# A decoder layer on one core: own context ahead of the given one, one of two sums by way of ACT, reciprocals in groups

## What was changed

For a sequence that gives, ACT and DVE now write the own part of the context (`ctx_hl`) ahead of the given part (`given`), each with a count of its own, where the own part came second and one count stood for both; DVE still waits for both of ACT's parts ahead of its own. The sum of the second heads (rows 64 to 127 of `o_ps`) is copied by ACT to a new tile in SBUF, `side`, and added by DVE later in the step (`side_add`); only the first heads' sum is added from PSUM. In later steps `x_add` comes ahead of `context_split_low`. From step 1 on, DVE takes the reciprocals of a step's seven tiles in three groups (0-1, 2-3, 4-6; a group that wraps around the 9 slots is two instructions) in place of seven. `lent_scales` moves from step 1 to step 0.

```diff
--- before.py
+++ after.py
@@ -385,7 +385,8 @@
         rows_a = sb("rows_a", [T, HALF, TOP2, ROW], BF16, room)
     ow.update((p, tile(f"ow{p}", [128, 2, 2, C], F16)) for p in (6, 7))
     pt_hl = tile("pt_hl", [LP, LC, 2, OT], F16)
-    tile("pt_rest", [128, LC * OT - 2 * 2 * C])
+    side = tile("side", [128, C])
+    tile("pt_rest", [128, LC * OT - 2 * 2 * C - C])
     ctx_hl = pairs("ctx_hl", [128, 2, 4, 128], F16)
     given = tile("given", [128, 2, 2, 4, T - OWN], F16)
     tile("ctx_rest", [128, 384])
@@ -529,6 +530,18 @@
     def laid_count(m, q):
         return LAID.index((m, q)) + 1
 
+    def own_count(m, q):
+
+        return 2 * m + q + 1 + sum(2 for b in range(m) if gives(b)) + (q if gives(m) else 0)
+
+    def given_count(m, q):
+
+        return own_count(m, q) + 1
+
+    def added_count(m):
+
+        return m + 1 + sum(1 for b in range(m + 1) if gives(b))
+
     def given_of(x, q):
         return given[:, q, x]
 
@@ -607,7 +620,7 @@
                     sp.dma_start(away, home).then_inc(x_moved, 16)
 
             def return_tokens(half, m):
-                sp.wait_ge(x_added, m + 1)
+                sp.wait_ge(x_added, added_count(m))
                 for z in range(HALF - 1):
                     home, away = lent(half, z)
                     sp.dma_start(home, away).then_inc(x_moved, 16)
@@ -949,7 +962,7 @@
 
                 if n == 0:
                     return
-                wait(pe, xc_low, 2 * (n - 1) + q)
+                wait(pe, xc_low, own_count(n - 1, q) - 1)
                 if n == 1 and q == 0:
                     pe.wait_ge(x1_added, B)
                 if q == 0:
@@ -970,9 +983,9 @@
                 p = pair_of(m, i)
                 if p < EARLY and m == 0:
                     pe.wait_ge(ow_low, p + 1)
-                pe.wait_ge(xc_low, 2 * m + q + 1)
-                if i == 0:
-                    wait(pe, x_added, m)
+                pe.wait_ge(xc_low, own_count(m, q))
+                if i == 0 and m:
+                    pe.wait_ge(x_added, added_count(m - 1))
                 if takes(m) and i % 2 == 0:
                     pe.wait_ge(pieces_laid, laid_count(m, q))
                 rows = 128 if takes(m) else T
@@ -1319,12 +1332,16 @@
                     act.wait_ge(xpv_done, 2 * (n - 1) + q + 1)
                     m, heads = n - 1, c_ps[:, 0:HT].rearrange("p (h t) -> p h t", h=4)
                     own_t = OWN if gives(m) else T
+                    act.activation(ctx_hl[q][:, 0, :, 0:own_t], heads[:, :, 0:own_t], ACT.Copy, scale=1.0 / PSCALE).then_inc(xc_high, 1)
                     if gives(m):
                         if m:
                             act.wait_ge(pieces_laid, laid_count(m - 1, q))
-                        act.activation(given_of(0, q), heads[:, :, OWN:T], ACT.Copy,
-                                       scale=1.0 / PSCALE)
-                    act.activation(ctx_hl[q][:, 0, :, 0:own_t], heads[:, :, 0:own_t], ACT.Copy, scale=1.0 / PSCALE).then_inc(xc_high, 1)
+                        act.activation(given_of(0, q), heads[:, :, OWN:T], ACT.Copy, scale=1.0 / PSCALE).then_inc(xc_high, 1)
+
+            def side_copy(m):
+                if m >= 0 and gives(m):
+                    act.wait_ge(out_done, 4 * m + 4)
+                    act.copy(side[0:OWN, :], o_ps[OWN:2 * OWN, :]).then_inc(x_added, 1)
 
             def exps(n, k):
                 z = slot(n, k)
@@ -1447,6 +1464,7 @@
                     x_query_weights_high(u + 1, 2 * (s - 2))
                 exps(n, 4)
                 x_context_high(n, 0)
+                side_copy(n - 2)
                 context_split_high(n)
                 route_part(INSIDE.get(n, ()))
                 x_probs_high(n, "B", 1)
@@ -1725,14 +1743,14 @@
 
             def x_context_low(n, q):
                 if n:
-                    dve.wait_ge(xc_high, 2 * (n - 1) + q + 1)
+                    dve.wait_ge(xc_high, given_count(n - 1, q) if gives(n - 1) else own_count(n - 1, q))
                     m, heads = n - 1, c_ps[:, 0:HT].rearrange("p (h t) -> p h t", h=4)
                     own_t = OWN if gives(m) else T
-                    if gives(m):
-                        dve.scalar_tensor_tensor(given_of(1, q), heads[:, :, OWN:T],
-                                                 1.0 / PSCALE, given_of(0, q), ALU.mult, ALU.subtract)
                     dve.scalar_tensor_tensor(ctx_hl[q][:, 1, :, 0:own_t], heads[:, :, 0:own_t], 1.0 / PSCALE, ctx_hl[q][:, 0, :, 0:own_t],
                                              ALU.mult, ALU.subtract).then_inc(xc_low, 1)
+                    if gives(m):
+                        dve.scalar_tensor_tensor(given_of(1, q), heads[:, :, OWN:T], 1.0 / PSCALE, given_of(0, q),
+                                                 ALU.mult, ALU.subtract).then_inc(xc_low, 1)
 
             def maxes(n, k):
                 z = slot(n, k)
@@ -1743,6 +1761,15 @@
                 z = slot(n, k)
                 dve.wait_ge(xexp_done, TILES * n + k + 1)
                 dve.reciprocal(erec[:, z:z + 1], esum[:, z:z + 1]).then_inc(xrec_done, 1)
+
+            def recips_of(n, first, last):
+
+                dve.wait_ge(xexp_done, TILES * n + last + 1)
+                z0, count = slot(n, first), last - first + 1
+                fit = min(count, SLOTS - z0)
+                for lo, some in ((z0, fit), (0, count - fit)):
+                    if some:
+                        dve.reciprocal(erec[:, lo:lo + some], esum[:, lo:lo + some]).then_inc(xrec_done, some)
 
             def weights_low(n, place):
 
@@ -1760,14 +1787,20 @@
                     dve.wait_ge(x_moved, 16 * 2 * (HALF - 1))
                 if m == HALF * SHARED_TURNS:
                     dve.wait_ge(x_moved, 16 * 4 * (HALF - 1))
-                if gives(m):
-                    xb = x_all[0:OWN, b, :]
-                    own.link(add(xb, o_ps[0:OWN, :], back[0:OWN, b:b + 1], xb, ALU.mult, ALU.add))
-                    add(xb, o_ps[OWN:2 * OWN, :], back[0:OWN, b:b + 1], xb, ALU.mult, ALU.add).then_inc(x_added, 1)
-                else:
-                    rows = 128 if takes(m) else T
-                    xb = x_all[0:rows, b, :]
-                    add(xb, o_ps[0:rows, :], back[0:rows, b:b + 1], xb, ALU.mult, ALU.add).then_inc(x_added, 1)
+                if m % HALF == 0 and m:
+                    dve.wait_ge(dve_chain, own.base + own.n)
+                rows = OWN if gives(m) else 128 if takes(m) else T
+                xb = x_all[0:rows, b, :]
+                add(xb, o_ps[0:rows, :], back[0:rows, b:b + 1], xb, ALU.mult, ALU.add).then_inc(x_added, 1)
+
+            def side_add(m):
+
+                if m >= 0 and gives(m):
+                    b = batch(m)
+                    dve.wait_ge(x_added, added_count(m))
+                    dve.scalar_tensor_tensor(x_all[0:OWN, b, :], side[0:OWN, :], back[0:OWN, b:b + 1], x_all[0:OWN, b, :],
+                                             ALU.mult, ALU.add).then_inc(dve_chain, 1)
+                    own.n += 1
 
             def lent_scales():
 
@@ -1788,7 +1821,7 @@
             def norm_stats(m):
 
                 if m >= 0 and m // HALF % OCTS == OCTS - 1 and not gives(m):
-                    dve.wait_ge(x_added, m + 1)
+                    dve.wait_ge(x_added, added_count(m))
                     dve.bn_stats(stats_all[:, batch(m), :], x_sb[:, batch(m), :]).then_inc(dve_chain, 1)
                     own.n += 1
 
@@ -1844,8 +1877,6 @@
 
             def early_part(n):
 
-                if n == 1:
-                    lent_scales()
                 if n == 3:
                     second_normal(B - 2)
                 if n == ROUTED + 3:
@@ -1891,57 +1923,50 @@
                 norm_stats(n - 2)
                 maxes(n, 0)
                 x_context_low(n, 0)
-                recips(n, 0)
                 pair_low(n, 3)
                 x_heads_low(n, 2)
                 maxes(n, 1)
                 maxes(n, 2)
-                recips(n, 1)
+                recips_of(n, 0, 1)
                 probs_low(n, "B", 0)
-                recips(n, 2)
                 x_heads_low(n, 3)
                 maxes(n, 3)
                 probs_low(n, "B", 1)
-                recips(n, 3)
+                recips_of(n, 2, 3)
                 probs_low(n, "B", 2)
                 maxes(n, 4)
                 maxes(n, 5)
-                recips(n, 4)
                 maxes(n, 6)
-                recips(n, 5)
-                recips(n, 6)
+                recips_of(n, 4, 6)
                 x_context_low(n, 1)
 
             def later_step(n):
                 maxes(n, 0)
                 probs_low(n, "A", 0)
                 maxes(n, 1)
-                recips(n, 0)
                 probs_low(n, "A", 1)
                 maxes(n, 2)
-                recips(n, 1)
+                recips_of(n, 0, 1)
                 weights_low(n, "A2")
                 probs_low(n, "A", 2)
                 maxes(n, 3)
-                recips(n, 2)
                 probs_low(n, "B", 0)
```

(13 more changed lines are left out.)

## The computation

```python
def _L0_xattn_ref(hidden_q, kv_c, Wq, w_kc_q, w_kc_kv, W_qr, W_kr, Wo):   # 16 heads
    q_hk = (hidden_q @ Wq.T).reshape(b, s, H, K)
    q_big = jnp.einsum('bshk,hkq->bshq', q_hk, w_kc_q)
    kv_rope = kv_c * cos[None] + _rotate_half(kv_c) * sin[None]
    q_r = jnp.einsum('bshq,hqr->bhsr', q_big, W_qr)
    k_r = jnp.einsum('bld,hdr->bhlr', kv_rope, W_kr)
    attn = jax.nn.softmax(jnp.einsum('bhsr,bhlr->bhsl', q_r, k_r), axis=-1)
    ctx_c = jnp.einsum('bhsl,bld->bhsd', attn, kv_rope)
    ctx_lat = jnp.einsum('bhsd,hkd->bshk', ctx_c, w_kc_kv)
    return ctx_lat.reshape(b, s, H * K) @ Wo.T

x = x + attn(layernorm(x))
x = x + _L0_xattn_ref(layernorm(x), ctx_512, ...)
x = x + moe(layernorm(x))
```

## Where the time went without the edit

| | |
|---|---|
| time, median of 3 runs | 566.76 us (566.15 to 568.26) |
| profiled execution, time | 567.62 us |
| profiled execution, span | 565.8 us |
| PE busy | 530.0 us (94%) |
| DVE busy | 396.7 us (70%) |
| ACT busy | 303.2 us (54%) |
| POOL busy | 279.7 us (49%) |
| 112 reciprocals of 128x1, DVE (L1745) | 17.5 us, 156 ns each |
| mean granted TensorE clock | 0.993 of full |

### Profiler output for the unedited kernel

How to read it: one execution, slowest core, us unless ns; L and a number is a source line. 1 busy time by engine, 2 the same in 40 slices (tenths; PEclk the granted TensorE clock), 3 DMA queues, 4 the chain that set the end, 5 groups by cost and what they waited for, 6 DMA issues and landing times. The chain is left out here.

```text
span 565.8 us, 9746 instructions
## 1 busy us (share of the span) xinstructions
PE 530.0 (94%) x3451; PEld 374.7 (66%) x3451; DVE 396.7 (70%) x911; ACT 303.2 (54%) x698; POOL 279.7 (49%) x358
## 2 busy tenths in 40 slices
PE   5889999999989989999999999999999998999985
PEld 4657766766767656677666776577677766885432
DVE  6575897895676797666876567774576757686763
ACT  3164745636665676646666356674567643522430
POOL 0579644455707548703667125763155534662560
PEclk9999999999999999999999999999999999799999
DMA  8976644777350713232893323243110037227628
GB/s 241 266 267 224 225 139 144 270 211 212 139 190 24 220 39 74 35 106 67 231 228 76 95 77 87 37 76 75 55 60 6 1 137 309 70 69 152 141 86 267
DMA packets 46242, 76.77 MB, mean 136 GB/s; under 512 B 20082, under 2 KB 30100, under 8 KB 45300
## 3 DMA queue, kind: packets, MB, share of 16 engines
q1 hardware_dynamic: 42948, 63.60, 36.2%
q0 software_dynamic: 2224, 10.73, 8.8%
q10 hardware_dynamic: 1024, 1.84, 1.0%
HBM read 57.36 MB, written 28.23 MB: 151 GB/s over the span
## 5 line engine op out<-in xcount | busy, mean ns | idle before, releaser
L2120 POOL TENSOR_TENSOR xprob<-xprob,erec 128x375 f32<-128x375 f32 x112 | 94.6, 850 | 136.3 <-DVE erec L1745 135.6
L1332 ACT ACTIVATE xprob<-s_ps,nmax 128x375 f32<-128x375 f32 x112 | 64.1, 573 | 57.6 <-DVE nmax L1740 55.5
L1740 DVE TENSOR_REDUCE nmax<-s_ps 128x1 f32<-128x375 f32 x112 | 59.6, 538 | 0.3 <-PE s_ps L64 0.3
L2113 POOL TENSOR_TENSOR prob<-prob,rec 112x1792 f32<-112x1792 f32 x8 | 25.5, 3185 | 51.5 <-DVE rec L1648 51.3
L62 PE MATMUL s_ps<-kvt,qt_hl 128*128 128x376 f32 x112 | 48.1, 429 | 2.7 <-ACT xprob L1332 2.1
L1723 DVE SCALAR_TENSOR_TENSOR pt_hl<-f_ps,pt_hl 125x384 f16<-125x384 f32 (+1 forms) x62 | 38.1, 615 | 16.8 <-ACT pt_hl L1314 15.5
L62 PE MATMUL k_ps<-ow,ctx_hl 128*128 128x512 f16 (+1 forms) x104 | 39.5, 380 | 1.2 <-issue 0.9
L64 PE MATMUL k_ps<-ow,ctx_hl 128*128 128x512 f16 (+1 forms) x104 | 39.4, 379 | 0.0
L63 PE MATMUL k_ps<-ow,ctx_hl 128*128 128x512 f16 (+1 forms) x104 | 39.4, 379 | 0.0
L64 PE MATMUL s_ps<-kvt,qt_hl 128*128 128x376 f32 x112 | 37.4, 334 | 0.0
L63 PE MATMUL s_ps<-kvt,qt_hl 128*128 128x376 f32 x112 | 37.4, 334 | 0.0
(11 more groups left out here) (383 smaller groups left out, 1489.9 us busy)
## 6 DMA issues: line engine op xcount, KB each, us to landing
w<-w_dram SPq DMA_DIRECT2D x6, 1024.0 KB, 9.8
raw_b<-in_raw SPq DMA_DIRECT2D x8, 640.0 KB, 5.2
raw_m<-in_raw SPq DMA_DIRECT2D x8, 576.0 KB, 4.6
raw_q<-in_raw SPq DMA_DIRECT2D x8, 512.0 KB, 7.2
ow_dram<-bw_sb SPq DMA_DIRECT2D x8, 512.0 KB, 5.8
ow_raw<-ow_dram SPq DMA_DIRECT2D x8, 512.0 KB, 3.3
qw_raw<-aw_dram SPq DMA_DIRECT2D x16, 256.0 KB, 3.1
w_dram<-in_w POOLq DMA_DIRECT2D x8, 512.0 KB, 5.5
```

What stands on the lines that cost most here:

```text
L1332: act.activation(xprob[z][:, 0:L], s_bank(n, k)[:, 0:L], ACT.Exp, bias=nmax[:, z:z + 1], accum_out=esum[:, z:z + 1]).then_inc(xexp_done, 1)
L1740: dve.tensor_reduce(nmax[:, z:z + 1], s_bank(n, k)[:, 0:L], X, ALU.max, negate=True).then_inc(xmax_done, 1)
L2113: pool.tensor_tensor(prob[q][:, :, :, :], prob[q][:, :, :, :], rec[q][:, :, :].unsqueeze(3).broadcast_to([T, PER, GROUPS, T]), ALU.mult).t ...
L2120: pool.tensor_tensor(xprob[z][:, 0:L], xprob[z][:, 0:L], erec[:, z:z + 1].broadcast_to([128, L]), ALU.mult).then_inc(xp_ready, 1)
```

## On the chip

Run time went up by 1.7%.

The changed kernel took 578.82 us (median of 10 runs, 575.28 to 582.84) where the kernel before, run again beside it, took 569.57 us (10 runs): a ratio of 1.017, 95% interval 1.0128 to 1.0212, so it is slower by some 9 us. The profiled execution was 581.96 us, its span 580.0 us. DVE did fewer instructions (858 against 911), as was meant. The two profiled executions lie further apart than the medians: of the 14.2 us between their spans TensorE's busy time took 6.1 us (536.1 against 530.0) and its idle time 8.1 us.

The account below looks back on a forecast made before the run. The prediction took TensorE to bound the kernel in the cross-attention steps. Gains of 0.9 + 0.3 + 0.5 + 0.3 = 2.0 us took 566.8 us to 564.8 us, with a range of 562.7 to 566.9 us.

Parts of the forecast that it names:

- the first context's low part: TensorE's longest wait, 1.0 us, in the cross-attention steps; moved scales and the later given-token split were to win 0.9 us.
- late starts of POOL's normalisations: Bundled reciprocals delaying POOL, TensorE waiting 0.2 us in each of 15 steps: 3 us, 569.8 us; slower by over 0.5%: 0.07.
- the 0.3 us wait: TensorE's wait for POOL's pieces; forecast to stay, since they need the given part, which now comes behind the own one.
- the output weights: TensorE's wait of 0.9 us for output weights; two reciprocals fewer ahead of it on DVE were to win 0.3 us.
- the exponentials: TensorE's waits of 1.3 us for exponentials, which wait in turn for DVE's maxima; 0.5 us was to be won.
- all later places: Later stretches, the least full of which left TensorE idle only 1.13 of 25 us; 0.3 us was to be won.
- the swap: In each shared turn, a 0.75 us PSUM addition becomes ACT's copy and an addition from SBUF, claimed off the path.

## Looking back

### Why the prediction was wrong

The forecast was 564.8 us, a gain of 2.0 us, with slower by over 0.5% at 7 in 100; the kernel became 9 us slower (ratio 1.017).

**The main cause.** DVE takes the reciprocals of tiles 4, 5 and 6 of a step in one go, so GpSimd (POOL) can't scale tile 4 until tile 6's exponential sum is there, and in the same way tile 0 has to wait for tile 1. POOL works in order, and behind tile 4 stand the split of the query weights, tiles 5 and 6, and at the start of the next step the copy of lent tokens' context (`lay_pieces`) that TensorE's output projection needs. TensorE waited for that copy 0.3 us before and 7.7 us, in six places, after. With the groups alone put into the kernel before, TensorE waited the same 7.7 us and took 581.51 us against 568.69; with the seven reciprocals put back into the changed kernel it took 568.69 us, ratio 1.0004; and with the groups kept but the second copies laid in the step before, ahead of tile 4, it took 568.17 us, ratio 0.9986. With tile 4's reciprocal alone taken out of its group it took 572.02 us, with 3.7 us of such waits: the hold on tile 4 is some two thirds of the loss, the other groups the rest.

**The size.** The stretch of output projections, seen by its first and last matmuls, before:

```profile
L64 PE MATMUL k_ps<-ow,ctx_hl x104: 377/379/379, 218.8 to 476.6; 128*128 128x512 f16 x72, 128*112 128x512 f16 x32
L996 PE MATMUL k_ps<-ow,ctx_hl x72: 376/379/403, 202.9 to 360.7; 128*64 128x512 f16 x72
```

and after:

```profile
L64 PE MATMUL k_ps<-ow,ctx_hl x104: 377/379/631, 220.5 to 487.5; 128*128 128x512 f16 x72, 128*112 128x512 f16 x32
L1009 PE MATMUL k_ps<-ow,ctx_hl x72: 376/379/404, 204.2 to 370.4; 128*64 128x512 f16 x72
```

It lasts 476.6 - 202.9 = 273.7 us before and 487.5 - 204.2 = 283.3 us after, 9.6 us more. Waits for the copies are 7.4 us of it. About 1.5 us more is the clock; the 0.7 us that is left was not traced. Behind the wait of 2.03 us TensorE's granted clock fell for a few microseconds (columns: length, busy us of PE, PEld, DVE, ACT and POOL, the clock, the DMA share, GB/s):

```profile
226.00:231.00 5.00, 2.73 (x18) 2.09 (x17) 4.08 (x9) 4.63 (x13) 4.97 (x8) 0.95 0.60 105
231.00:236.00 5.00, 5.00 (x20) 2.58 (x19) 1.06 (x3) 0.70 (x3) 2.40 (x4) 0.71 0.00 0
```

The matmuls of 512 columns started 0.43 us apart there (231.10, 231.53) and 0.22 us apart elsewhere, that is at 1.2 and not 2.4 GHz: from the first of this projection to the third score matmul behind it took 3.15 us (230.72 to 233.87), and 1.63 us before the change (226.86 to 228.49). The Trainium skill, "TensorE: Matmul & The Clock Gate", section "Wait — 56ns, not 53.3ns?", gives 426.7 and about 215.7 ns from start to start for 512 columns at the two rates; by that, the trace agrees. With the groups alone the clock of the same 5 us was 0.66, with seven reciprocals it was 1.00. Behind the waits of 1.62, 1.75 and 1.83 us at the other places the matmuls of 512 columns stayed 0.22 us apart. The profiled execution is also 3.3 us longer behind this stretch (92.5 against 89.2 us), with a granted clock of 0.92 there against 0.96; no run tells whether that follows from the change.

**What was right.** TensorE bounds this stretch, so beside the clock only what it waits for counts. The wait for the first context's low part fell from 1.0 to 0.3 us, 0.7 of the 0.9 us forecast; right behind it the wait for turned probabilities grew from 0.4 to 0.7 us and took 0.3 us of that back.

**The step that failed.** The prediction named late starts of POOL's normalisations as the strongest way to end slower, priced them at 0.2 us a step, and set them aside because POOL idles much of each step. What came was not a small wait at every step for the late tiles themselves (0.4 us in all) but six waits for the copy behind them, four of them of 1.6 to 2.0 us, 7.7 us in all. POOL's idle time is an average. Between tile 4 and the copy POOL had none: its rows before run from 218.76 to 226.9 us with no wait for DVE among them, and the copy ended only as TensorE came for it, which the 0.3 us wait already showed. The prediction saw that wait, asked only whether its own inputs (the given part) moved, and did not ask what stood ahead of it in POOL's order.

**Terms that didn't come.** A gain of 0.3 us was forecast for the output weights and 0.5 us for the exponentials. With seven reciprocals put back the two waits were 1.2 and 2.2 us, with the groups kept and the copies early 1.3 and 2.2 us, against 1.2 and 2.1 us before: nothing from either. The groups cut DVE's reciprocals in count, from 112 to 59 instructions of about 0.16 us, and this bought no time in any run.

**What the rest of the change is worth.** Own context first, ACT's copy, the later addition and the moved scales together gave 568.69 us against 568.69 us. The profile of that run shows what cancels. It wins 0.7 us at the first context. It also wins an idle time of TensorE in the third shared turn that the profile puts down to no engine; in the kernel before it ends as DVE ends the second of its two additions from PSUM:

```profile
362.93 0.75 DVE L1766 SCALAR_TENSOR_TENSOR x_all<-k_ps,back,x_all 64x512 f32<-64x512 f32 x1
...
363.78 0.38 PE L62 MATMUL k_ps<-ow,ctx_hl 128*128 128x512 f16 x1 [0.86 <-issue]
```

With one of the two sums taken by ACT this idle time is gone from the profiles, and with the groups alone it stays (0.8 us). The forecast had 0.3 us for all later places. So that addition was on TensorE's path here, where the prediction called the swap off the path; that this addition is what TensorE waited for is read from the times and the program, not tested by itself. Against these two, 1.6 us together, stand waits for the copies of 1.6 us instead of 0.3, and 0.2 us more for the turned probabilities. Two of the change's effects point towards later copies: the given part is written last, and the later addition runs beside POOL (below). No run separates them.

### What to carry to other kernels

Before bundling small instructions, ask of each consumer when its first item comes, and what stands behind that item in the consumer's own order: an engine that is idle half the time can still have no slack on the one stretch where another engine is about to need it. A wait of 0.3 us on the bounding engine marked a chain with no slack here, and most of the delay upstream was then paid: POOL's copy came 2.2 us later, and TensorE's wait grew by 1.7 us. Where work must be bundled, move the piece that the bounding engine needs ahead of the held items, as the run with early copies did.

### What the runs showed of the hardware

The later addition reads two operands from SBUF. In step 2 it ran at 220.93 us for 0.73 us, and POOL's two normalisations from 221.17 us took 1.93 us together:

```profile
220.93 0.73 DVE L1801 SCALAR_TENSOR_TENSOR x_all<-side,back,x_all 64x512 f32<-64x512 f32 x1
```

The same two took 1.58 us with the groups alone, where that addition still came from PSUM; with seven reciprocals and the SBUF addition the three tiles of this place took 2.80 us against 2.35 before. In the other order DVE is the one that is held: with the seven reciprocals put back into the changed kernel, an addition that began while POOL split query weights took 1.17 us. Where both began together, both took longer:

```profile
292.53 1.55 POOL L2160 TENSOR_TENSOR qw<-qw_raw,qw 128x640 fp32r<-128x640 f32 x1
...
293.45 1.17 DVE L1801 SCALAR_TENSOR_TENSOR x_all<-side,back,x_all 64x512 f32<-64x512 f32 x1
...
365.72 2.80 POOL L2154 TENSOR_TENSOR xprob<-xprob,erec 128x375 f32<-128x375 f32 x3 [0.19 <-POOL rstd L116]
365.72 1.35 DVE L1801 SCALAR_TENSOR_TENSOR x_all<-side,back,x_all 64x512 f32<-64x512 f32 x1
```

The last pair stands in POOL's order ahead of the copy that TensorE waited 0.97 us for, at 374.06 us of that run. The Trainium skill, "SBUF — State Buffer", section "SBUF: two separate sides", says that the two engines share a port pair as an exclusive lock, also for a DVE operation with two SBUF inputs beside a GpSimd one that reads SBUF, and that the other blocks. The trace agrees in direction: POOL lost 0.35 us beside an addition of 0.73 us in the one case, and DVE about 0.44 us (1.17 against 0.73) in the other. Moving a sum from PSUM to SBUF was thus not free for POOL in this kernel.

A reciprocal of three columns took 0.177 us on average, one of a single column 0.156 us, so nearly all of it is the cost of one instruction.
